# First LayerNorm's sums folded before the sum products, its root moved among the set-up's copies, and the last attention units reordered

## The diff under test

For pair 0's first LayerNorm, VectorE adds the upper eight rows of each chunk of 16 to the lower eight, for x and for its squares; TensorE then sums 8 products of 512 columns instead of 32. ScalarE's root, deviation(0), stands behind the first copies of the set-up instead of the last. GpSimd begins its quarter of the normalising once VectorE's first quarter is done. In the last attention units, the two halves of unit 7's exponentials follow one another on ScalarE, and pair 0's last part of bn_stats with its variance is moved back, in between and behind the halves of unit 7's normalising.

```diff
--- before.py
+++ after.py
@@ -124,11 +124,10 @@
               ("values", 1, 4), ("values", 1, 5), ("bn2", 0, 1), ("normalise", u), ("exp0", u + 1),
               ("turn", u), ("exp1", u + 1), ("scores", u + 2), ("softmax", u + 2), ("bn2", 0, 2),
               ("mix", u), ("values", 1, 6), ("values", 1, 7), ("normalise", u + 1), ("residual", u), ("exp0", u + 2),
-              ("turn", u + 1), ("exp1", u + 2), ("scores", u + 3), ("softmax", u + 3), ("bn2", 0, 3),
-              ("mix", u + 1), ("normalise", u + 2), ("residual", u + 1), ("exp0", u + 3),
-              ("variance2", 0), ("turn", u + 2), ("exp1", u + 3), ("deviation2", 0),
-              ("mix", u + 2), ("normalise", u + 3, 0), ("residual", u + 2), ("normalise", u + 3, 1),
-              ("inverse2", 0), ("turn", u + 3),
+              ("turn", u + 1), ("exp1", u + 2), ("scores", u + 3), ("softmax", u + 3),
+              ("mix", u + 1), ("normalise", u + 2), ("residual", u + 1), ("exp0", u + 3), ("exp1", u + 3),
+              ("turn", u + 2), ("normalise", u + 3, 0), ("bn2", 0, 3), ("normalise", u + 3, 1), ("variance2", 0),
+              ("deviation2", 0), ("mix", u + 2), ("residual", u + 2), ("inverse2", 0), ("turn", u + 3),
               ("mix", u + 3), ("residual", u + 3)]
     steps += [("bn2", 1, part) for part in range(4)] + [("variance2", 1)]
     for g in range(8):
@@ -328,7 +327,8 @@
         N_WEIGHTS, N_LATE = 10, 7
 
         sums = [ps_s[:, 0, :], ps_s[:, 1, :]]
-        squares = [xn[:, 0], qt2[:, TOKENS:].rearrange("p (a f) -> p a f", a=N)]
+        squares = xn[:, 0]
+        folded = qt2[:, 0:4 * 512].rearrange("p (c a f) -> p c a f", c=4, f=N)
 
         def product_done(engine, g):
 
@@ -428,12 +428,11 @@
             nc.gpsimd.memset(eps, BN_EPS).then_inc(zeros_set, 1)
             nc.gpsimd.memset(zeros[:], 0.0).then_inc(zeros_set, 1)
 
-            pool.wait_ge(mean_ready, 1)
+            normalised(pool, 0, 0)
             last = slice(48, N)
             nc.gpsimd.tensor_tensor(xn[:, 0, last], xr[:, 0, last], st[:, 0, 5].unsqueeze(1).to_broadcast([P, 16, N]),
                                     ALU.subtract).then_inc(pool_chain, 1)
             pool.wait_ge(pool_chain, 5)
-            pool.wait_ge(mean_ready, 2)
             nc.gpsimd.tensor_tensor(xn[:, 0, last], xn[:, 0, last], st[:, 0, 7].unsqueeze(1).to_broadcast([P, 16, N]),
                                     ALU.mult).then_inc(xn_last, 1)
             normalised(pool, 0, 2)
@@ -520,6 +519,7 @@
             nc.scalar.copy(kvw[:], ps_t[:, 0, N:N + P])
             nc.scalar.copy(wo_bd[:], ps_t[:, 0, 192:320])
             nc.scalar.copy(v_bd[:], ps_t[:, 0, 320:448]).then_inc(t_free, 1)
+            deviation(0)
             act.wait_ge(t_full, 2)
             nc.scalar.copy(i50[:, N:QW], ps_t[0:N, 1, P:P + T50]).then_inc(t_free, 1)
             act.wait_ge(t_full, 3)
@@ -527,7 +527,6 @@
                 nc.scalar.copy(comb[N * s:N * s + N, s, N:QW], ps_t[N * s:N * s + N, 0, 0:T50])
             nc.scalar.copy(qbias[:], ps_t[:, 0, 64:64 + QW])
             nc.scalar.copy(obias[:], ps_t[:, 0, 192:194]).then_inc(t_free, 1)
-            deviation(0)
 
             def copy_rows(kind, g):
                 t, n = t_use["rows", kind, g], x_use[kind, g]
@@ -667,18 +666,23 @@
                                         ALU.add).then_inc(var_ready, 1)
                 nc.vector.tensor_scalar(st[:, n % 2, 5], m, 0.5, None, ALU.mult).then_inc(mean_ready, 1)
 
-            def square(h, rows):
-
-                nc.vector.tensor_tensor(squares[h][:, rows], xr[:, h, rows], xr[:, h, rows], ALU.mult).then_inc(squared, 1)
+            def fold(c):
+
+                dve.wait_ge(x_part[c], 32)
+                a = 16 * c
+                nc.vector.tensor_tensor(folded[:, c], xr[:, 0, a:a + 8], xr[:, 0, a + 8:a + 16], ALU.add).then_inc(squared, 1)
+                sq = squares[:, a:a + 16]
+                link(nc.vector.tensor_tensor(sq, xr[:, 0, a:a + 16], xr[:, 0, a:a + 16], ALU.mult))
+                nc.vector.tensor_tensor(sq[:, 0:8], sq[:, 0:8], sq[:, 8:16], ALU.add).then_inc(squared, 1)
 
             def variance_of_sums(n):
 
                 m, d, v, q = st[:, n % 2, 0], st[:, n % 2, 1], st[:, n % 2, 2], st[:, n % 2, 3]
                 for k, (total, to) in enumerate(zip(sums, (m, v))):
-                    dve.wait_ge(sums_full, n // 2 * 2 + k + 1)
+                    dve.wait_ge(sums_full, k + 1)
                     ins = nc.vector.tensor_reduce(to, total.rearrange("p (a f) -> p f a", f=N), AX.X, ALU.add)
                     ins.then_inc(sums_read, 1)
-                dve.wait_ge(sums_read, n // 2 * 2 + 2)
+                dve.wait_ge(sums_read, 2)
                 nc.vector.tensor_scalar(st[:, n % 2, 5], m, 1.0 / N, None, ALU.mult).then_inc(mean_ready, 1)
                 link(nc.vector.scalar_tensor_tensor(d, m, 1.0 / (N * N), m, ALU.mult, ALU.mult))
                 link(nc.vector.scalar_tensor_tensor(q, v, 1.0 / N, d, ALU.mult, ALU.subtract))
@@ -709,8 +713,7 @@
             def stats1(h):
                 if h == 0:
                     for c in range(4):
-                        dve.wait_ge(x_part[c], 32)
-                        square(0, slice(16 * c, 16 * c + 16))
+                        fold(c)
                     setup()
                     variance_of_sums(0)
                 else:
@@ -922,22 +925,14 @@
                 return nc.tensor.matmul(o, l, r, start=True, stop=True)
 
 
-            def add_rows(h, rows, k, first, last):
-
-                source = (xr[:, h], squares[h])[k]
-                for a in range(rows.start, rows.stop, 8):
-                    ins = nc.tensor.matmul(sums[k], ident, source[:, a:a + 8].rearrange("p a f -> p (a f)"),
-                                           start=(first and a == rows.start), stop=(last and a == rows.stop - 8))
-                if last:
-                    ins.then_inc(sums_full, 1)
-
             pe.wait_ge(id_in, 16)
             for c in range(4):
-                rows = slice(16 * c, 16 * c + 16)
-                pe.wait_ge(x_part[c], 32)
-                add_rows(0, rows, 0, c == 0, c == 3)
-                pe.wait_ge(squared, c + 1)
-                add_rows(0, rows, 1, c == 0, c == 3)
+                for k, source in enumerate((folded[:, c], squares[:, 16 * c:16 * c + 8])):
+                    pe.wait_ge(squared, 2 * c + k + 1)
+                    ins = nc.tensor.matmul(sums[k], ident, source.rearrange("p a f -> p (a f)"),
+                                           start=(c == 0), stop=(c == 3))
+                    if c == 3:
+                        ins.then_inc(sums_full, 1)
             pe.wait_ge(w_in, 16 * N_WEIGHTS)
             pe.wait_ge(raw_in, 16 * 6)
             s0, s1 = slot(0), slot(1)
```

## What the kernel has to compute

```python
def _ln_c(v, eps=1e-06):          # over the channels of each pixel
    m = jnp.mean(v, axis=1, keepdims=True); s = jnp.var(v, axis=1, keepdims=True)
    return (v - m) / jnp.sqrt(s + eps)
# conv block, on _ln_c(x):
q = einsum(Wq, xc) + bq;  c1 = conv5x5(q, Wc1) + bc1
offset = tanh(einsum(Wc2, c1)) * 5.0
x_sampled = grid_sample_bilinear(xc, grid + offset)
k = einsum(Wk, x_sampled) + bk;  v = einsum(Wv, x_sampled) + bv + rel_bias
attn = softmax(q @ k.T * SCALE)   # 64x64 per (image, channel)
x = x + (attn @ v) @ Wo.T + bo
# ffn block, on tokens t of x: second LayerNorm, product with W, batch norm, then
y_t = sigmoid(wx_t + y_(t-1) @ V.T)   # a scan over tokens
x = x + y
```

## Where the time went without the edit

| quantity | before |
|---|---|
| median of 3 runs | 367.88 us (366.98 to 369.04) |
| profiled execution, its time | 367.65 us |
| profiled execution, its span | 365.9 us |
| mean granted TensorE clock | 0.873 |
| PE busy | 244.5 us (67%) |
| DVE (VectorE) busy | 269.0 us (74%) |
| ACT (ScalarE) busy | 137.4 us (38%) |
| POOL (GpSimd) busy | 188.3 us (51%) |

### One profiled run, no edit

The page is one execution under the profiler, slowest core; times in us unless marked ns, Lnnn a source line. Parts: engine busy times, 40 slices in busy tenths (PEclk is TensorE's granted clock), DMA queues, the critical chain, the costliest instruction groups (busy, mean ns, idle before and its releaser), DMA issues.

```text
span 365.9 us, 6793 instructions
## 1 busy us (share of the span) xinstructions
PE 244.5 (67%) x2484; PEld 199.4 (54%) x2484; DVE 269.0 (74%) x670; ACT 137.4 (38%) x464; POOL 188.3 (51%) x170
## 2 busy tenths in 40 slices
PE   2993988000588876769475564886787998999500
PEld 1473787000577775768365454785785766666200
DVE  1355772999788876992986769776997998988670
ACT  0111332100133312126671625239886665566300
POOL 1023070577777777777777777300008146938700
PEclk9995799755699989699996969699999999999955
DMA  9989991136993333333336353432069830000297
GB/s 144 169 303 159 215 242 45 58 106 159 295 305 106 105 108 104 96 102 107 102 102 158 103 144 102 116 61 60 18 142 226 193 63 2 0 1 2 57 209 194
DMA packets 60513, 45.59 MB, mean 125 GB/s; under 512 B 38016, under 2 KB 54272, under 8 KB 60096
## 3 DMA queue, kind: packets, MB, share of 16 engines
q1 hardware_dynamic: 52160, 25.94, 33.3%
q0 software_dynamic: 6144, 16.79, 15.1%
q10 hardware_dynamic: 2176, 2.43, 3.6%
HBM read 28.49 MB, written 16.65 MB: 123 GB/s over the span
## 4 chain that ended last, share of the span: by engine, by line
DVE 37%; PE 35%; POOL 13%; issue 8%; DMA 2%; ACT 1%; SPq 0%; DVEq 0%
POOL ring L455 12%; PE ps_q L922 8%; PE ps_t L922 6%; DVE bn L650 5%; PE ps_s L929 4%; PE ps_t L1040 4%; DVE bns L837 3%; DVE vpr L878 2%; DVE ring L782 2%; DVE xn L782 2%; PE ps_s L1138 2%; PE ps_t L997 2%; DVE qt L741 2%; DVE xn L728 2%; PE ps_t L1138 2%
## 5 line engine op out<-in xcount | busy, mean ns | idle before, releaser
L455 POOL DMA_INDIRECT ring<-quads,idx x92 | 92.0, 1000 | 40.6 <-issue 27.1
L543 ACT COPY xt<-ps_t 128x512 f32<-128x512 f32 (+1 forms) x80 | 40.1, 503 | 86.2 <-PE ps_t L997 80.3
L455 POOL DMA_INDIRECT xn<-quads,idx x36 | 35.7, 991 | 11.0 <-issue 10.7
L922 PE MATMUL ps_q<-comb,xt 128*128 128x228 f32 x128 | 32.4, 379 | 8.1 <-DVE vpr L743 8.0
L922 PE MATMUL ps_q<-kvw,xt 128*128 128x128 f32 x256 | 37.1, 293 | 0.0
L922 PEld LDWEIGHTS ps_q<-kvw,xt 128*128 128x128 f32 x256 | 34.6, 210 | 0.1
L997 PE MATMUL ps_t<-kc,xn 128*128 128x128 f32 x100 | 19.0, 291 | 23.4 <-DVE xn L728 15.2
L997 PE MATMUL ps_t<-kc,ring 128*128 128x128 f32 x92 | 17.8, 325 | 22.9 <-DVE ring L786 22.6
L782 DVE TENSOR_TENSOR ring<-ring,wt 128x512 f32<-128x512 f32 x46 | 29.6, 685 | 2.7 <-DMA ring<-quads,idx 2.7
L467 POOL TENSOR_TENSOR qt<-xr,st 128x1024 f32<-128x1024 f32 x4 | 9.3, 2368 | 42.8 <-DVE st L690 42.8
L582 ACT ACTIVATE xn<-ps_s,mx 128x64 f32<-128x64 f32 x96 | 28.9, 344 | 0.9 <-DVE mx L809 0.9
(11 more groups left out here) (208 smaller groups left out, 582.9 us busy)
## 6 DMA issues: line engine op xcount, KB each, us to landing
quads<-xn SPq DMA_DIRECT2D x12, 512.0 KB, 8.1
x_dram<-xr SPq DMA_DIRECT2D x16, 256.0 KB, 4.4
xr<-in_x SPq DMA_DIRECT2D x8, 256.0 KB, 7.0
vpr<-in_rel_bias SPq DMA_DIRECT2D x1, 2048.0 KB, 8.0
xr<-in_x SPq DMA_DIRECT2D x2, 1024.0 KB, 18.6
vpr<-x_dram SPq DMA_DIRECT2D x8, 256.0 KB, 5.2
vpr<-x_dram SPq DMA_DIRECT2D x2, 1024.0 KB, 10.3
out<-vpr SPq DMA_DIRECT2D x16, 128.0 KB, 2.5
```

What stands on the lines that cost most here:

```text
L455: nc.gpsimd.indirect_dma_start(to[:, k].rearrange("p q f -> p (q f)"), None, quads[h].rearrange("(t c) f -> t (c f)", c=2), bass.IndirectO ...
L543: nc.scalar.copy(xt[:, n % 2, 0:k].rearrange("p k c -> p (k c)"), ps_t[:, t % 2, 0:k * P]).then_inc(t_free, 1)
L922: return nc.tensor.matmul(o, l, r, start=True, stop=True)
```

## On the chip

The edit saved 1.5% of the run time.

| | before | after |
|---|---|---|
| median | 368.46 us (366.98 to 369.11, 4 runs) | 363.54 us (362.54 to 364.27, 4 runs) |
| profiled execution: time, span | 367.65 us, 365.9 us | 362.54 us, 360.7 us |
| mean granted TensorE clock of it | 0.873 | 0.862 |

The ratio of the two kernels is 0.9849, with a 95% interval of 0.9816 to 0.9882: 1.5% faster, which is about 5.6 us (the medians themselves differ by 4.9 us). Ratios leave out a slow run, one more than 1.5% above the fastest of its kernel; that is one run in this document, of 370.16 us, of the kernel with the root put back.

The account below looks back on a forecast made before the run. TensorE's first turn, held by ScalarE's late root and VectorE's normalising, would then be bound by the set-up alone. Gain 6.7 us less 0.5 is 6.2, less 1.0 for the last units is 5.2: 362.7 us, range 360.0 to 365.8.

Parts of the forecast that it names:

- the set-up alone: First LayerNorm: sums end near 20.5, plus 9.2 us of set-up; first turn moves from 36.93 to about 30.2, gaining 6.7 us.
- The contention the forecast named: First normalising: VectorE's multiplication takes 3.25 us instead of 1.2 while GpSimd multiplies beside it, before the first turn.
- full DMA queues: From the first turn to the end: the 6.7 us gain is carried through, less 0.5 us for queues then still full.
- its rival: Set-up: with 8 sum products clock falls to 0.50, its 9.2 us double, tail costs 2 us: 372 us; slower 0.04.
- the tail: Last attention units: moved bn_stats and variance delay VectorE; TensorE's warm-up hides part; 1 us counted lost.
- its idle 2.36 us was eaten up: Last units: VectorE's 2.8 us of bn_stats and variance behind the first half's normalising use up its idle 2.36 us.
- the residual came 0.5 us later: Last units: with VectorE's idle time eaten up, the residual was to come about 0.5 us later.
- GpSimd's scaling 2 us later: Last units: the inverse that releases GpSimd's scaling at 275.68 was to come about 2 us later.

## Review

### Why the prediction was right, and where a step missed

**The main cause** of the 1.5% is that the root of the first LayerNorm no longer stands behind the set-up's copies. Before, ScalarE took it at 31.44 and TensorE turned the first normalised rows at 36.93; after, the root is at 22.30 and the turn at 30.05. The forecast said that the set-up alone would now set the first turn, near 30.2: the end of the sums near 20.5 (measured: last pair of sum products from 19.55 to 20.68) plus the 9.2 us that the set-up took before (measured: 9.3 to the end of the last copy). That step held in time and in mechanism, for the turn waited for the last copy. With the folded sums in place, moving the root alone took the first turn from 35.45 to 30.00 and the ratio from 0.9958 to 0.9803. A kernel with the new set-up and the old order of the last units took 363.0 us, ratio 0.9842 (0.9821 to 0.9863), against 0.9849 for the whole change.

**Shares of the parts.** With the folded sums alone the turn came at 35.45 and the ratio was 0.9958 (0.9937 to 0.998). With the early root added, and GpSimd still working beside VectorE, the turn came at 30.00 and the ratio was 0.9803 (0.9775 to 0.983). So folding alone is worth 1.5 us at the first turn (36.93 to 35.45) and the root's place 5.45 us more. The parts are not additive, for each shortens the same line of work until the set-up's last copy becomes the limit. Taken away from the whole change, folding counts for more: with 32 sum products again and all else new the turn came at 32.58, 2.53 us later, ratio 0.9938 (0.9913 to 0.9963); with the root put back and all else new it came at 33.18, 3.13 us later, ratio 0.9931 (0.9908 to 0.9954). Both of these profiles also hold a fall of the clock in the last units, described below, so their times are not the price of the one part alone. GpSimd's wait is worth nothing at the first turn once the root is early, 30.05 with it and 30.00 without, because the first quarter is normalised before the set-up ends. With the root left behind it is worth 2.27 us there (35.45 without the wait, 33.18 with it). Whether the wait costs time later is open: with the old order of the last units the ratio was 0.9803 without it and 0.9842 with it, and the intervals just overlap.

**The contention the forecast named** was real: VectorE's multiplication of 128x1024 elements took 3.25 us beside GpSimd and 1.23 us alone. The Trainium skill, page "SBUF — State Buffer", section "Who interferes with whom", says that a VectorE instruction with two SBUF inputs contends with a GpSimd instruction that reads SBUF. This trace agrees: in the changed kernel the same operation took 1.23 us at 24.46, alone, and 3.25 us at 26.85, beside GpSimd.

**The loss between first turn and convolution was put down to the wrong thing.** The forecast took 0.5 us off the 6.7 for full DMA queues. Between the first turn and the first gather no wait for a DMA appeared in the trace. Instead 1.14 us went to TensorE's clock between the first turn (6.88 us earlier) and the convolution (5.74 earlier): before, rows were turned at 0.50 of the clock for about 3.6 us, after for 5.9, until 36. Products at half pace lose half of those 2.3 us, an estimate of 1.1 us from these rows. The forecast used the clock for its rival alone, a set-up at half pace giving 372 us. The clock did fall, near 22 us, but the set-up did not slow down: at 0.50 the 64x2 products still ran at 19 in 2 us. The step it missed is that the products behind the set-up, 228 columns wide, do go at half pace. The Trainium skill, page "TensorE: Matmul & The Clock Gate", section "What's actually happening", says that the clock has a half-rate and a full-rate state, set by how busy TensorE has been recently. The trace shows both levels, but it also shows the clock falling while the 64x2 products kept TensorE recorded busy for 2.00 of 2.00 us, and there the measurement decides. Why the clock stayed low for 5.9 us here and 3.3 in the kernel with unfolded sums is not settled by the runs.

**The step that failed is the tail**, the last attention unit, counted as 1.0 us lost: VectorE would do 2.8 us of bn_stats and the variance behind the first half of unit 7's normalising, so that its idle 2.36 us was eaten up, the residual came 0.5 us later, and GpSimd's scaling 2 us later. In the profiles none of the three came. From unit 7's maximum to the last residual it took 13.85 us instead of 14.26, VectorE's idle was still 1.99 us, and GpSimd's scaling started 11.95 us behind that maximum (270.74) instead of 11.98 (275.68). The mis-sized term is the cost of the moved bn_stats. The forecast names what they add behind unit 7's first half, and not what they free ahead of unit 6: before, unit 6's first multiplication began 4.43 us after the start of unit 7's maximum (268.13), behind the bn_stats; after, it began 1.57 us after it (260.36). VectorE was not the limit any more, either. It had normalised unit 7's second half by 267.6, while TensorE began to turn unit 7 at 269.44, behind ScalarE's exponentials and copies (to 266.33) and then its own products for unit 6 and its warm-up (products whose result nobody reads).

What the order does cost was not in the sum. ScalarE's 16 exponentials in a row keep TensorE waiting 2.6 to 2.7 us for the copies of unit 6. In two executions, of the kernels with the late root and with unfolded sums, the granted clock fell to 0.50 around that wait and the stretch took 15.70 and 15.87 us; in the two others with this order it stayed at 1.00 and the stretch took 13.85 and 13.86. With the old order it took 14.25 to 14.27 us in all four profiles. On its own, without the new set-up, the new order made the kernel 0.38% slower (ratio 1.0038, 1.0012 to 1.0065; medians 369.96 against 369.11 us). The fall of the clock could do that, but the one profile of that kernel does not contain it behind the exponentials, so this cause is argued and not shown. Together with the new set-up the order made no difference that can be measured.

**That the sum came out is partly luck.** The forecast was 6.7 less 0.5 less 1.0, which is 5.2 us; the spans of the two profiles differ by 5.2 as well, but by another way: 6.88 at the first turn, 1.14 lost to the clock up to the convolution, 0.47 gained between the first gather and unit 4's maximum, 1.30 lost between unit 4's and unit 7's maximum, 0.41 gained in the tail, 0.1 lost behind it. The 0.47 is no effect that can be named, for over the eight profiles (the two kernels and six variants, with the work of that stretch the same in all) it took 175.5 to 177.1 us. The 1.30 is the clock again, and not tied to the change. TensorE waits 2.7 us there in every kernel. In six of eight profiles the clock fell to 0.50 around that wait and the stretch took 21.9 to 22.0 us, also with the old set-up; in the other two, the kernel before and the changed kernel with its root put back, it stayed at 1.00 and the stretch took 20.7. Such falls are worth 1.3 to 2 us each, so two single profiles compare no finer than that. What the forecast had right in its mechanism is the first turn; that the median, 363.54 us, lies so close to the forecast 362.7 is chance in part.

### What to carry to other kernels

An operation that needs little but stands last in an in-order queue delays all that waits for it: VectorE idled 5.80 us for a root of 0.27 us that ScalarE could have taken once the variance was there. When several parts shorten the same line of work, price each against the next limit (here the set-up's last copy), for behind that limit they stop counting. Work moved from one place to another on an engine is to be counted at both, here 2.8 us freed as well as 2.8 us added. Putting one engine's work in a row opens a gap on another, and on TensorE a gap can also cost clock.

### What was not expected of the hardware

- The tiny 64x2 products of the set-up kept their pace when the granted clock halved (19 instructions in 2 us at 1.00, 18 at 0.73, 19 at 0.50), while the turning and projecting of rows went from 14 instructions in 2 us to 7. During those tiny products TensorE was recorded busy without a gap (2.00 of 2.00 us), and the clock fell all the same.
- TensorE's start-up clock differs between executions: with 32 sum products back to back the second four took 1.88 us in one and 2.84 and 2.88 in two others, and with the same set-up the first turn came at 36.93 in the one and at 37.90 in one of the others. Folded, with 8 products and gaps between them, the first turn lay between 29.67 and 30.05 in the three kernels that have folded sums and an early root.
- In the last four attention units a wait of 2.6 to 2.7 us on TensorE was enough for the granted clock to fall to 0.50, but not always: it fell within the wait or within 1.3 us behind it in 8 of 12 such waits (6 of 8 between unit 4's and unit 7's maximum, 2 of 4 behind the 16 exponentials in a row).
